# The last stage of a MetaFormer layer on Trainium2: larger load pieces, four load buffers, and the sum divided over three engines

## The chip, the cores and the metric

The kernel runs on 1 core of one Trainium2 chip. The metric is the device time of one execution in microseconds (us). It is the median of several runs; the profile is one further execution, with its own time.

## What is computed

The reference is one layer of a MetaFormer in fp32. A deformable 3x3 convolution with batch normalisation and ReLU is added to the input. Each of the 18,432 pixels is then a token of 256 channels; it is normalised and goes to the two best of eight experts, whose results, weighted by two gates, are added to it. Cut to what matters here:

```python
def _moe(tokens, router_w, w1, b1, w2, b2):
    probs = jax.nn.softmax(tokens @ router_w.T, axis=-1)
    rw, re = jax.lax.top_k(probs, 2)
    rw = rw / jnp.maximum(rw.sum(-1, keepdims=True), 1e-12)
    combine = jnp.zeros((N, E)).at[jnp.arange(N)[:, None], re].set(rw)
    out = tokens
    for e in range(E):
        h = jax.nn.gelu(tokens @ w1[e] + b1[e], approximate=False)
        out = out + combine[:, e:e + 1] * (h @ w2[e] + b2[e])
    return out

t = _to_tokens(x)
t = t + _L0_ffn_ref(_ln_t(t), ...)
x = _from_tokens(t, x)
```

## The kernel before, in words

Five stages follow each other, each with its own loops on every engine, tied together by semaphores.

1. Normalisation over channels, the convolution of the offsets, and a table in memory with a 4 KB row (four corners of 256 channels) for each place.
2. The gather: 1,296 indirect loads on POOL's queue fetch 128 table rows each into `patch` (line 492); VectorE blends the corners (line 817), TensorE transposes and multiplies (lines 1209 and 1222).
3. The router, in groups of 512 tokens. `base` (128 partitions x 144 tiles x 256, in SBUF) keeps the token plus its normalised form, `gates` its two weights. `token_at` holds for each token the row of `results` to which an expert's answer belongs; VectorE copies it into the token's row (line 923), and POOL scatters the rows to the experts' places in memory (line 503). ScalarE's scaling of line 632 opens the router's step, VectorE's add of line 874 follows it.
4. The experts: 80 blocks of 512 rows. SP loads rows (`xrow`, line 441) and weights (`wexp`, line 445); TensorE transposes the rows (line 1317) and runs two layers (lines 1326 and 1336); VectorE adds the bias into `yrow` (line 1060) once the scatter that used this half of `yrow` one block earlier has landed (line 1059); POOL scatters `yrow` to `results`, 1 KB a row, two instructions for each half block (line 520).
5. The last stage, which the change rebuilds. `results` holds the first experts' answers to all tokens and then the second experts'. It works on 36 groups of 512 tokens, four tiles of 128 each. SP waits until every scatter has landed (line 455), then loads for each group the two sets of answers into `ygot` (line 459; 512 KB a load, 512 pieces of 1 KB, as token t x 128 + p goes to partition p). There are two buffers. VectorE copies the group's gates (line 1109), multiplies the four tiles of first answers by their gate and adds `base` (line 1119), waits for these results, and does the same with the four tiles of second answers. TensorE transposes the sums (line 1366, eight passes for four tiles x two halves of the channels) into PSUM, ScalarE copies them to `res` (line 708, one copy of 128x1024), SP stores `res` (line 464; 512 KB, 256 pieces of 2 KB).

SP's order in the last stage is: load two groups; then for each group wait for `summed` (VectorE done), load the group after next, wait for `res_ready` (ScalarE done), store. All loads and stores of SP go through one queue. VectorE's, TensorE's and ScalarE's loops take the groups in order; ScalarE waits for the store of two groups ago (`res_out`) before it overwrites `res`, TensorE waits for `res_ready` of two groups ago before it overwrites PSUM.

Of the kernel before, what the change touches and what calls it, by code (L numbers as in the profile page):

```python
# [16 lines left out]
F32 = mybir.dt.float32  # L17
# [3 lines left out]
ALU = mybir.AluOpType  # L21
ACT = mybir.ActivationFunctionType
AX_X = mybir.AxisListType.X

P = 128
B, C, H, W = 2, 256, 96, 96
HW = H * W
N = B * HW
HALVES = C // P
# [10 lines left out]
TILES = N // P  # L40
# [17 lines left out]
MG = 512  # L58
MT = MG // P
MGROUPS = N // MG  # L60
TOP = 2
DEPTH = 6
TOKBUF = 6
BLOCK = 512
BLOCKS = TOP * N // BLOCK + EXPERTS
# [2 lines left out]
WPACK = B1_AT + HALVES  # L68
HB = BLOCK // 2
HJ = HB // P  # L70

LN_C_EPS, LN_T_EPS, BN_EPS = 1e-6, 1e-5, 1e-5


def inside_loop(i):

    return not isinstance(i, int)


def build_metaformer(nc, x, w_off, b_off, w_dcn, b_dcn, gamma, beta, router, experts,  # L80
# [9 lines left out]
    results = nc.dram_tensor("results", [BLOCKS * BLOCK + TOP * N, C], F32).ap()  # L90
    patches = table.rearrange("(r e) (k c) -> r e k c", e=ENT, k=CORNERS)

    with ExitStack() as ctx:
        def sb(name, shape, dt=F32, scope=ctx):
            return scope.enter_context(nc.sbuf_tensor(name, shape, dt))

        def sem(name):
            return ctx.enter_context(nc.semaphore(name))


        ident = sb("ident", [P, P])
# [9 lines left out]
        token_at = sb("token_at", [P, TILES])  # L111
        row_at = sb("row_at", [P, 2, HJ])
        rws = sb("rws", [P, HALVES, EXPERTS])
# [10 lines left out]
        rowat = sb("rowat", [P, EXPERTS])  # L124
        limit = sb("limit", [P, EXPERTS])
        free = sb("free", [P, 1])


        s12 = ExitStack()
# [40 lines left out]
        base = sb("base", [P, N // P, C], F32, s3)  # L170
        gates = sb("gates", [P, N // P, TOP], F32, s3)
# [43 lines left out]
        se = ExitStack()  # L215
# [4 lines left out]
        b1s = wexp[:, :, B1_AT:]  # L220
        xrow = sb("xrow", [P, 2, HJ, ROW], F32, se)
        has_token = sb("has_token", [P, 2, HJ], F32, se)
        row_no = sb("row_no", [P, 2, HJ], F32, se)
        second = sb("second", [P, 2, HJ], F32, se)
        dest = sb("dest", [P, 2, HJ], F32, se)
        dest_i = sb("dest_i", [P, 2, 2, HJ], I32, se)
# [3 lines left out]
        yrow = sb("yrow", [P, 2, HJ, C], F32, sy)  # L230
        sy.close()

        ygot = sb("ygot", [P, 2, TOP * MT, C], F32, se)
        gate_now = sb("gate_now", [P, 2, MT, TOP], F32, se)
        fin = sb("fin", [P, 2, MT, C], F32, se)
        res = sb("res", [P, 2, HALVES, MG], F32, se)
        se.close()
        s3.close()

        banks = ctx.enter_context(nc.psum_tensor("banks", [P, 8, 512], F32))  # L240
# [24 lines left out]
        f_ps = [banks[:, 2 * s:2 * s + 2, :] for s in range(2)]  # L265
# [79 lines left out]
        dest_done = sem("dest_done")  # L345
        y_out = [sem(f"y_out{u}") for u in range(2)]

        gates_staged = sem("gates_staged")
        fetched = [sem(f"fetched{s}") for s in range(2)]
        dve_sum = sem("dve_sum")  # L350
        summed = sem("summed")
        sum_transposed = sem("sum_transposed")
        res_ready = sem("res_ready")
        res_out = [sem(f"res_out{s}") for s in range(2)]
        AHEAD = 2
# [3 lines left out]
        with nc.Block() as block:  # L359
# [3 lines left out]
            def _(sp):  # L363
# [90 lines left out]
                for u in range(2):  # L454
                    sp.wait_ge(y_out[u], 16 * HJ * BLOCKS)

                def load_results(g, s):
                    for a in range(TOP):
                        sp.dma_start(ygot[:, s, a * MT:(a + 1) * MT], results[bass.ds(BLOCKS * BLOCK + a * N + g * MG, MG), :]
                                     .rearrange("(t p) c -> p t c", p=P)).then_inc(fetched[s], 16)  # L460

                def store_sums(g, s):
                    sp.wait_ge(res_ready, g + 1 + AHEAD)
                    sp.dma_start(out[:, :, bass.ds(g * MG, MG)], res[:, s]).then_inc(res_out[s], 16)

                for s in range(2):
                    load_results(s, s)
                with sp.Fori(0, MGROUPS // 2 - 1) as q:
                    for s in range(2):
                        sp.wait_ge(summed, 2 * q + s + 1 + AHEAD)  # L470
                        load_results(2 * q + s + 2, s)
                        store_sums(2 * q + s, s)
                for s in range(2):
                    store_sums(MGROUPS - 2 + s, s)
                for s in range(2):
                    sp.wait_ge(res_out[s], 16 * (MGROUPS // 2))

# [47 lines left out]
            def _(act):  # L525
# [165 lines left out]
                with act.Fori(0, BLOCKS // 2) as q:  # L691
                    for s in range(2):
                        for u in range(2):
# [3 lines left out]
                            for m in range(HALVES):  # L697
                                last = nc.scalar.activation(hid[:, u, m], h_ps[u][:, m], ACT.Gelu, bias=b1s[:, s, m:m + 1])  # L698
                            last.then_inc(gelu_done, 1)


                act.sem_inc(res_ready, AHEAD)

                def result(g, s):
                    act.wait_ge(sum_transposed, g + 1 + AHEAD)
                    if inside_loop(g) or g >= 2:
                        act.wait_ge(res_out[s], g // 2 * 16)
                    nc.scalar.activation(res[:, s], f_ps[s], ACT.Copy).then_inc(res_ready, 1)

                for g in range(2):  # L710
                    result(g, g)
                with act.Fori(1, MGROUPS // 2) as q:
                    for s in range(2):
                        result(2 * q + s, s)


            @block.vector
            def _(dve):
# [5 lines left out]
                for h in range(HALVES):  # L724
# [4 lines left out]
                    last = nc.vector.memset(cols[:, :, W + 1:WP], 0.0)  # L729
# [113 lines left out]
                def link3(ins):  # L843
                    n3[0] += 1
                    ins.then_inc(dve3, 1)
                    dve.wait_ge(dve3, n3[0])

                dve.wait_ge(bnst_done, SGROUPS)
                for m in range(HALVES):
                    last = nc.vector.bn_aggr(bnmv[:, m], stats[:, m].rearrange("p g s -> p (g s)"))  # L850
# [8 lines left out]
                nc.vector.memset(ones16[:], 1.0)  # L859
                nc.vector.tensor_copy(before16[:], before[:])  # L860
                nc.vector.memset(free[:], float(EXPERTS * BLOCK))
                link3(nc.vector.tensor_scalar(limit[:], rowat[:], float(BLOCK), None, ALU.add))

                def statistics(i, s, x1, stats, logits, tokens):
# [240 lines left out]
                expert_block(BLOCKS - 1, 1, False)  # L1105


                def stage_gates(g, s):
                    nc.vector.tensor_copy(gate_now[:, s].rearrange("p t a -> p (t a)"),
                                          gates[:, bass.ds(g * MT, MT), :].rearrange("p t a -> p (t a)")).then_inc(gates_staged, 1)  # L1110

                def add_results(g, s):
                    dve.wait_ge(gates_staged, g + 1)
                    dve.wait_ge(fetched[s], (g // 2 + 1) * (16 * TOP))
                    dve.wait_ge(sum_transposed, g + 1)
                    for a in range(TOP):
                        for t in range(MT):
                            src = base[:, bass.ds(g * MT + t, 1), :].rearrange("p t c -> p (t c)") if a == 0 else fin[:, s, t]
                            last = nc.vector.scalar_tensor_tensor(fin[:, s, t], ygot[:, s, a * MT + t],  # L1119
                                                                  gate_now[:, s, t, a:a + 1], src, ALU.mult, ALU.add)  # L1120
                        if a == 0:
                            last.then_inc(dve_sum, 1)
                            dve.wait_ge(dve_sum, g + 1)
                    last.then_inc(summed, 1)

                for s in range(2):
                    stage_gates(s, s)
                dve.sem_inc(summed, AHEAD)
                with dve.Fori(0, MGROUPS // 2 - 1) as q:
                    for s in range(2):  # L1130
                        add_results(2 * q + s, s)
                        dve.wait_ge(summed, 2 * q + s + 1 + AHEAD)
                        stage_gates(2 * q + s + 2, s)
                for s in range(2):
                    add_results(MGROUPS - 2 + s, s)


            @block.tensor
            def _(pe):
# [216 lines left out]
                expert_block(BLOCKS - 1, 1, False)  # L1356


                pe.sem_inc(sum_transposed, AHEAD)
                with pe.Fori(0, MGROUPS // 2) as q:  # L1360
                    for s in range(2):
                        pe.wait_ge(summed, 2 * q + s + 1 + AHEAD)
                        pe.wait_ge(res_ready, 2 * q + s + 1)
                        for t in range(MT):
                            for h in range(HALVES):
                                last = nc.tensor.transpose(f_ps[s][:, h, t * P:(t + 1) * P], fin[:, s, t, h * P:(h + 1) * P], ident[:])  # L1366
                        last.then_inc(sum_transposed, 1)


# ---- launch: one core. The host lays the arrays out by partition and adds constants of the shapes.  # L1370
# [54 lines left out]
```

## Time and profile before

| what | us |
|---|---|
| runs shown, median of 3 (3540.07 to 3546.07) | 3543.22 |
| profiled execution, its own time | 3545.43 |
| its span, first to last instruction | 3543.6 |
| mean granted TensorE clock over the span | 0.911 |
| first load of the last stage (line 459) | 3347.3 |

The span is cut into 40 equal slices in the page's second part. There the DMA engines move 402 to 409 GB/s all through the gather, some 215 GB/s in the expert stage, and 308 and 278 GB/s in the last two slices, which hold the last stage. A line of the profile names the engine, the line of the code, and the tiles as out<-in; a bracket behind a timeline row gives the engine's idle time ahead of it and what ended it.

### The profile page before, as it was taken

The page shows a single profiled execution, that of the slowest core. Times are in us where ns is not written, and L with a number is a line of the kernel's source. Part 1 is how long each engine was busy: PE and PEld are TensorE (multiplying, and loading weights), DVE is VectorE, ACT ScalarE, POOL GpSimd, SP SyncE. Part 2 cuts the span into 40 slices and gives each one's busy share as a digit, 9 for nine tenths or more (in the row PEclk, how much of TensorE's full clock was granted, in tenths as well). Part 3 has the DMA queues.
Part 4 walks back from the last instruction along what each step waited for, and adds up shares of the span by engine and source line. Part 5 has one row for each costly group of instructions (what it writes and reads, how often), then busy time and mean ns, then how long its engine had stood idle before and what let it go on. Part 6 is the DMA issues. An engine that isn't in the chain of part 4 may idle for free.

```text
span 3543.6 us, 53827 instructions
## 1 busy us (share of the span) xinstructions
PE 2887.7 (81%) x14049; PEld 2146.1 (61%) x14049; DVE 2606.8 (74%) x8120; ACT 1625.0 (46%) x3209; POOL 1818.5 (51%) x1908
## 2 busy tenths in 40 slices
PE   2888869999999999999999998565545999999733
PEld 2555547666666666666666666333324888888632
DVE  2555499999999999999999998676772444444466
ACT  0333335555555555555555555666651222222211
POOL 0000067767676667777667674276675444444300
PEclk9999989999999999999999999666667999999855
DMA  5888779999999999999999997455534777776698
GB/s 176 243 243 245 217 308 409 409 409 409 409 409 409 407 408 407 406 405 404 403 405 405 404 405 282 147 180 180 167 133 155 216 215 216 214 214 213 197 308 278
DMA packets 423817, 1069.36 MB, mean 302 GB/s; under 512 B 45896, under 2 KB 169928, under 8 KB 423500
## 3 DMA queue, kind: packets, MB, share of 16 engines
q0 software_dynamic: 215808, 759.59, 54.3%
q1 hardware_dynamic: 207820, 307.63, 29.0%
q8 instruction: 73, 1.20, 0.1%
q14 instruction: 116, 0.95, 0.1%
HBM read 872.23 MB, written 194.81 MB: 301 GB/s over the span
## 4 chain that ended last, share of the span: by engine, by line
DMA 46%; PE 19%; DVE 13%; issue 8%; ACT 5%; POOL 5%; SPq 4%; DVEq 0%; ACTq 0%; POOLq 0%
DMA patch<-patch_table,index 38%; PE banks L1336 8%; PE banks L1326 6%; DVE banks L817 4%; DMA xin<-in_x 3%; POOL patch_table L503 3%; DMA ygot<-results 3%; SPq L396 2%; DVE blend L817 2%; POOL patch L492 2%; DMA patch_table<-tok,to_row 2%; DVE fin L1119 1%; PE banks L1317 1%; ACT banks L591 1%; PE banks L1148 1%
## 5 line engine op out<-in xcount | busy, mean ns | idle before, releaser
L492 POOL DMA_INDIRECT patch<-patch_table,index x1296 | 1215.9, 938 | 963.3 <-DVE bnmv L831 459.4
L1222 PE MATMUL banks<-samp,wdcn 128*128 128x256 f32 x5184 | 1227.6, 380 | 0.0
L817 DVE SCALAR_TENSOR_TENSOR banks<-patch,weight,banks 128x256 f32<-128x256 f32 x2592 | 1119.5, 483 | 103.3 <-ACT banks L591 61.8
L1222 PEld LDWEIGHTS banks<-samp,wdcn 128*128 128x128 f32 x5184 | 935.9, 191 | 100.5
L591 ACT ACTIVATE banks<-patch,weight 128x256 f32<-128x256 f32 x1296 | 615.9, 478 | 706.1 <-DMA patch<-patch_table,index 466.8
L1209 PE MATMUL banks<-ident,blend 128*128 128x128 f32 x2592 | 478.8, 294 | 160.8 <-DVE blend L817 127.7
L817 DVE SCALAR_TENSOR_TENSOR blend<-patch,weight,banks 128x256 f32<-128x256 f32 x1296 | 560.8, 474 | 0.0
L1209 PEld LDWEIGHTS banks<-ident,blend 128*128 128x128 f32 x2592 | 262.0, 141 | 471.9 <-issue 359.4
L520 POOL DMA_INDIRECT results<-yrow,dest_i x320 | 307.0, 959 | 346.5 <-DVE yrow L1060 269.6
L503 POOL DMA_INDIRECT patch_table<-tok,to_row x288 | 295.4, 1026 | 217.2 <-DVE to_row L998 134.3
L598 ACT ACTIVATE samp<-banks 128x512 f32<-128x512 f32 x648 | 375.3, 579 | 47.3 <-PE banks L1222 46.8
L1336 PE MATMUL banks<-wexp,hid 128*128 128x256 f32 x1280 | 307.0, 382 | 4.9
L1326 PE MATMUL banks<-xT,wexp 128*128 128x256 f32 x1280 | 292.3, 382 | 1.7 <-DMA wexp<-in_experts 1.7
L1326 PEld LDWEIGHTS banks<-xT,wexp 128*128 128x128 f32 x1280 | 245.1, 192 | 36.1 <-issue 2.1
L1336 PEld LDWEIGHTS banks<-wexp,hid 128*128 128x128 f32 x1280 | 230.5, 190 | 39.6 <-ACT hid L698 14.1
L698 ACT ACTIVATE hid<-banks,wexp 128x256 f32<-128x256 f32 x320 | 129.9, 473 | 246.7 <-PE banks L1326 246.2
L1060 DVE TENSOR_TENSOR yrow<-banks,wexp 128x512 f32<-128x512 f32 x160 | 110.6, 691 | 167.2 <-PE banks L1336 164.2
L1168 PE MATMUL banks<-xpad,woff 128*96 (+1 forms) x576 | 218.4, 533 | 8.4 <-ACT zsh L547 8.4
L1053 DVE COPY xT<-banks 128x512 f32<-128x512 f32 x160 | 109.6, 685 | 137.6 <-PE banks L1317 137.6
L738 DVE BATCH_NORM_STATS2 lnst<-banks 96x6 f32<-96x256 f32 x192 | 68.2, 414 | 165.9 <-PE banks L1148 165.9
L1366 PE MATMUL banks<-ident,fin 128*128 128x128 f32 x288 | 70.7, 427 | 126.9 <-DVE fin L1119 126.9
L698 ACT ACT_TABLE_LOAD x40 | 51.3, 1283 | 264.2 <-PE banks L1326 264.2
(158 smaller groups left out, 2420.5 us busy)
## 6 DMA issues: line engine op xcount, KB each, us to landing
patch_table<-xn SPq DMA_DIRECT2D x192, 384.0 KB, 4.9
wexp<-in_experts SPq DMA_DIRECT2D x80, 641.0 KB, 4.2
xrow<-patch_table SPq DMA_DIRECT2D x160, 258.0 KB, 2.8
ygot<-results SPq DMA_DIRECT2D x72, 512.0 KB, 5.0
patch<-patch_table,index POOLq DMA_INDIRECT x1296, 20.2
xin<-in_x SPq DMA_DIRECT2D x48, 384.0 KB, 5.4
conv_result<-cres SPq DMA_DIRECT2D x36, 512.0 KB
co<-conv_result SPq DMA_DIRECT2D x36, 512.0 KB
```

The costliest lines, as they stand in the source:

```text
L492: pool.indirect_dma_start(patch[:, n % SLOTS, :], None, table, bass.IndirectOffsetOnAxis(ap=index[:, tile, k:k + 1], axis=0),).then_inc(ga ...
L503: pool.indirect_dma_start(rows, bass.IndirectOffsetOnAxis(ap=to_row[:, q, a * MT + t:a * MT + t + 1], axis=0), tok[:, q, t, :], None).then ...
L520: pool.indirect_dma_start(results, bass.IndirectOffsetOnAxis(ap=dest_i[:, s, u, j:j + 1], axis=0), yrow[:, u, j], None).then_inc(y_out[u], 16)
L591: nc.scalar.activation(acc_ps[n % ACCS], patch[:, n % SLOTS, 0:C], ACT.Copy, scale=weight[:, tile, k, 0:1]).then_inc(prod_done, 1)
L598: nc.scalar.activation(samp[:, t % 2], st_ps[t % 2], ACT.Copy).then_inc(samp_ready, 1)
L698: last = nc.scalar.activation(hid[:, u, m], h_ps[u][:, m], ACT.Gelu, bias=b1s[:, s, m:m + 1])
L817: ins = nc.vector.scalar_tensor_tensor(blend[:, t % 2, j] if c == CORNERS - 1 else acc, patch[:, n % SLOTS, c * C:(c + 1) * C], weight[:, ...
L1168: last = nc.tensor.matmul(z_ps, woff[:, h, dy].rearrange("p b j -> p (b j)"), xpad[:, h, bass.ds((row + dy) * WP, ROWS * WP)], start=(dy = ...
L1209: last = nc.tensor.transpose(st_ps[t % 2][:, h, j * P:(j + 1) * P], blend[:, t % 2, j, h * P:(h + 1) * P], ident[:])
L1222: last = nc.tensor.matmul(cv_ps[g % 2][:, m], wdcn[:, h, k, m * P:(m + 1) * P], samp[:, t % 2, h], start=(k == 0 and h == 0 and m == 0), s ...
L1326: last = nc.tensor.matmul(h_ps[u][:, m], w1s[:, s, h, m * P:(m + 1) * P], xT[:, u, h], start=(h == 0), stop=(h == HALVES - 1))
L1336: last = nc.tensor.matmul(y_ps[u][:, j], hid[:, u, h, j * P:(j + 1) * P], w2s[:, s, h], start=(h == 0), stop=(h == HALVES - 1))
```

## The change

Two constants are new: FETCHES = 4 (load buffers) and BY_PE = 2 (tiles of a group whose second answer goes by ScalarE and TensorE). Loads: `token_at` is changed once, ahead of the router, by five small VectorE instructions, so that row g x 512 + p x 4 + t of `results` belongs to token g x 512 + t x 128 + p. A partition's four tokens of a group then stand next to each other, and a load has 128 pieces of 4 KB. There are four buffers instead of two, and SP loads group g+4 when TensorE is done with group g.

The sum: VectorE adds `gate x first answer + base` for all four tiles, in place in `ygot`, but `gate x second answer` only for tiles 2 and 3. For tiles 0 and 1 ScalarE multiplies the second answer by its gate, in place, and TensorE transposes both parts into the same PSUM region, the second accumulating onto the first. TensorE so has 12 passes a group instead of eight. The copy of the gates and the tile `fin` are gone, and the hardware loops are written out.

```diff
+        triple_p = sb("triple_p", [P, 1])
...
+        ygot = sb("ygot", [P, FETCHES, TOP * MT, C], F32, sf)
+        res = sb("res", [P, 2, HALVES, MG], F32, sf)
...
-                        sp.dma_start(ygot[:, s, a * MT:(a + 1) * MT], results[bass.ds(BLOCKS * BLOCK + a * N + g * MG, MG), :]
-                                     .rearrange("(t p) c -> p t c", p=P)).then_inc(fetched[s], 16)
+                        sp.dma_start(ygot[:, g % FETCHES, a * MT:(a + 1) * MT], results[BLOCKS * BLOCK + a * N + g * MG:BLOCKS * BLOCK + a * N + (g + 1) * MG, :]
+                                     .rearrange("(p t) c -> p t c", p=P)).then_inc(fetched[g % FETCHES], 16)
...
+                for g in range(FETCHES):
+                    load_results(g)
+                for g in range(MGROUPS):
+                    if g + FETCHES < MGROUPS:
+                        sp.wait_ge(sum_transposed, g + 1)
+                        load_results(g + FETCHES)
+                    store_sums(g)
...
+                def scale_seconds(g):
+                    s = g % FETCHES
+                    act.wait_ge(fetched[s], (g // FETCHES + 1) * (16 * TOP))
+                    for t in range(BY_PE):
+                        last = nc.scalar.activation(ygot[:, s, MT + t], ygot[:, s, MT + t], ACT.Copy,
+                                                    scale=gates[:, g * MT + t, 1:2])
+                    last.then_inc(seconds_scaled, 1)
...
+                for g in range(MGROUPS):
+                    scale_seconds(g)
+                    if g >= 1:
+                        result(g - 1)
+                result(MGROUPS - 1)
...
+                link3(nc.vector.tensor_scalar(triple_p[:], token_at[:, 0:1], -float(BLOCKS * BLOCK), 3.0, ALU.add, ALU.mult))
+                for t in range(MT):
+                    link3(nc.vector.tensor_scalar(token_at[:, t:TILES:MT], token_at[:, t:TILES:MT], triple_p[:, 0:1],
+                                                  -float((P - 1) * t), ALU.add, ALU.add))
...
+                    for t in list(range(BY_PE, MT)) + list(range(BY_PE)):
+                        last = nc.vector.scalar_tensor_tensor(ygot[:, s, t], ygot[:, s, t], gates[:, g * MT + t, 0:1],
+                                                              base[:, g * MT + t], ALU.mult, ALU.add)
+                    last.then_inc(firsts_added, 1)
+                    dve.wait_ge(firsts_added, g + 1)
+                    for t in range(BY_PE, MT):
+                        last = nc.vector.scalar_tensor_tensor(ygot[:, s, t], ygot[:, s, MT + t], gates[:, g * MT + t, 1:2],
+                                                              ygot[:, s, t], ALU.mult, ALU.add)
+                    last.then_inc(summed, 1)
...
+                    if g >= 2:
+                        pe.wait_ge(res_ready, g - 1)
+                    pe.wait_ge(seconds_scaled, g + 1)
+                    pe.wait_ge(firsts_added, g + 1)
+                    for h in range(HALVES):
+                        for t in range(BY_PE):
+                            for a in range(TOP):
+                                nc.tensor.matmul(f_ps[g % 2][:, h, t * P:(t + 1) * P], ygot[:, s, a * MT + t, h * P:(h + 1) * P], ident[:],
+                                                 is_transpose=True, start=(t == 0 and a == 0), stop=(a == TOP - 1), skip_group_check=True)
+                    pe.wait_ge(summed, g + 1)
+                    for h in range(HALVES):
+                        for t in range(BY_PE, MT):
+                            last = nc.tensor.matmul(f_ps[g % 2][:, h, t * P:(t + 1) * P], ygot[:, s, t, h * P:(h + 1) * P], ident[:],
+                                                    is_transpose=True, start=False, stop=True, skip_group_check=True)
+                    last.then_inc(sum_transposed, 1)
```

## Rows read from the trace of the kernel before

**Rows 1.** windows of the gather and of the last stage: length, busy us by engine, PEclk, DMA share, GB/s

```profile
500.00:2200.00 1700.00, 1567.81 (x7680) 1160.09 (x7678) 1597.42 (x3980) 980.78 (x2060) 1184.81 (x1266) 1.00 1.01 403
...
3365.00:3505.00 140.00, 54.12 (x221) 43.44 (x222) 96.73 (x248) 27.63 (x27) 0.00 (x0) 0.50 0.93 309
```

**Rows 2.** groups of instructions by line from 3330 us to the end

```profile
L1119 DVE SCALAR_TENSOR_TENSOR fin<-ygot,gate_now,base 128x256 f32<-128x256 f32 x144 | 60.2, 479 | 59.6 <-DMA ygot<-results 52.7 <-PE banks L1366 5.5 <-issue 1.3
...
L1109 DVE COPY gate_now<-gates 128x8 f32 (+1 forms) x36 | 6.0, 171 | 7.6 <-DVE fin L1119 7.6
```

**Rows 3.** timeline of one group in the last stage: start, us, engine and line

```profile
3367.59 1.67 DVE L1119 SCALAR_TENSOR_TENSOR fin<-ygot,gate_now,base 128x256 f32<-128x256 f32 x4 [0.47 <-DMA ygot<-results]
...
3369.29 1.67 DVE L1119 SCALAR_TENSOR_TENSOR fin<-ygot,gate_now,fin 128x256 f32<-128x256 f32 x4
...
3371.09 1.96 PE L1366 MATMUL banks<-ident,fin 128*128 128x128 f32 x8 [2.35 <-DVE fin L1119]
...
3373.22 1.02 ACT L708 ACTIVATE res<-banks 128x1024 f32<-128x1024 f32 x1 [3.29 <-PE banks L1366]
```

**Rows 4.** SP's timeline in the last stage: the first loads, group 3's, group 35's

```profile
3347.32 10.62 SPq L459 DMA_DIRECT2D ygot<-results  x6
...
3361.27 1.15 SPq L459 DMA_DIRECT2D ygot<-results  x2
...
3525.30 1.02 SPq L459 DMA_DIRECT2D ygot<-results  x2
```

**Rows 5.** DMA queue and landing times, 3365 to 3505 us

```profile
q1 hardware_dynamic: 36478, 43.25, 92.5%
...
ygot<-results SPq DMA_DIRECT2D x56, 512.0 KB, 5.0
```

**Rows 6.** DMA rate in 40 slices of 0.5 us, 3400 to 3420 us

```profile
GB/s 332 358 393 412 395 295 141 289 367 297 344 381 375 404 418 209 88 199 365 350 377 387 369 393 365 217 205 344 336 348 371 391 422 401 303 145 207 317 264 301
```

**Rows 7.** DMA in the gather, 1000 to 1010 us

```profile
DMA packets 1122, 4.08 MB, mean 408 GB/s; under 512 B 125, under 2 KB 125, under 8 KB 1122
```

**Rows 8.** DMA rate in 40 slices of 0.2 us, 3348 to 3356 us, loads alone

```profile
GB/s 0 15 113 159 72 159 148 210 200 159 266 328 369 399 379 384 389 394 369 369 348 353 333 374 379 364 379 343 343 384 348 343 343 317 266 215 133 82 0 0
```

**Rows 9.** DMA in the expert stage, 2900 to 3330 us

```profile
DMA packets 33551, 91.82 MB, mean 214 GB/s; under 512 B 6011, under 2 KB 6011, under 8 KB 33551
...
q1 hardware_dynamic: 23264, 63.74, 53.7%
...
xrow<-patch_table SPq DMA_DIRECT2D x107, 258.0 KB, 2.8
```

**Rows 10.** DMA of the last two stores alone, 3536 to 3544 us

```profile
q1 hardware_dynamic: 544, 1.05, 34.8%
...
out_y<-res SPq DMA_DIRECT2D x1, 512.0 KB, 3.1
```

**Rows 11.** ScalarE's in-place scaling ahead of the router, line 632

```profile
L632 ACT ACTIVATE co<-co,bnbias,bnscale x72: 797/798/814, 2215.9 to 2608.1; 128x512 f32<-128x512 f32 x72
```

**Rows 12.** timeline of the expert stage, TensorE

```profile
3002.25 0.60 PE L1317 MATMUL banks<-ident,xrow 128*128 128x128 f32 x4
...
3006.59 3.62 PE L1326 MATMUL banks<-xT,wexp 128*128 128x256 f32 x16
```

**Rows 13.** timeline between the convolution and the router, VectorE

```profile
2217.54 1.23 DVE L874 TENSOR_TENSOR co<-co,xx 128x1024 f32<-128x1024 f32 x1 [4.19 <-ACT co L632]
```

**Rows 14.** the stores of line 464 in the last stage

```profile
L464 SPq DMA_DIRECT2D out_y<-res x36: 545/564/686, 3360.1 to 3540.1; - x36
```

**Rows 15.** expert stage: who waited for the scatter, its landing, and the timeline

```profile
  DVE yrow L1060: 3.0, 2
...
DMA to landing us min/median/max: 2.4/3.6/4.9
...
3010.01 0.96 POOL L520 DMA_INDIRECT results<-yrow,dest_i  x1 [0.30 <-issue]
...
3014.97 0.69 DVE L1060 TENSOR_TENSOR yrow<-banks,wexp 128x512 f32<-128x512 f32 x1 [0.78 <-PE banks L1336]
```

More of the change, by code:

```diff
@@ L70 @@
 HJ = HB // P
+FETCHES = 4
+BY_PE = 2
 LN_C_EPS, LN_T_EPS, BN_EPS = 1e-6, 1e-5, 1e-5
@@ L231, in build_metaformer @@
         sy.close()
[L233 to L236, printed above, removed]
         se.close()
+        sf = ExitStack()
+        ygot = sb("ygot", [P, FETCHES, TOP * MT, C], F32, sf)
+        res = sb("res", [P, 2, HALVES, MG], F32, sf)
+        sf.close()
         s3.close()
@@ L346, in build_metaformer @@
         y_out = [sem(f"y_out{u}") for u in range(2)]
-        gates_staged = sem("gates_staged")
-        fetched = [sem(f"fetched{s}") for s in range(2)]
-        dve_sum = sem("dve_sum")
+        fetched = [sem(f"fetched{s}") for s in range(FETCHES)]
+        firsts_added = sem("firsts_added")
+        seconds_scaled = sem("seconds_scaled")
         summed = sem("summed")
@@ L455, in _, with load_results, store_sums @@
                     sp.wait_ge(y_out[u], 16 * HJ * BLOCKS)
-                def load_results(g, s):
+                def load_results(g):
                     for a in range(TOP):
-                        sp.dma_start(ygot[:, s, a * MT:(a + 1) * MT], results[bass.ds(BLOCKS * BLOCK + a * N + g * MG, MG), :]
-                                     .rearrange("(t p) c -> p t c", p=P)).then_inc(fetched[s], 16)
[L462 to L474, printed above, removed]
+                        sp.dma_start(ygot[:, g % FETCHES, a * MT:(a + 1) * MT], results[BLOCKS * BLOCK + a * N + g * MG:BLOCKS * BLOCK + a * N + (g + 1) * MG, :]
+                                     .rearrange("(p t) c -> p t c", p=P)).then_inc(fetched[g % FETCHES], 16)
+                def store_sums(g):
+                    sp.wait_ge(res_ready, g + 1)
+                    sp.dma_start(out[:, :, g * MG:(g + 1) * MG], res[:, g % 2]).then_inc(res_out[g % 2], 16)
+                for g in range(FETCHES):
[5 more added lines that the diff above has]
+                    store_sums(g)
                 for s in range(2):
@@ L699, in _, with result @@
                             last.then_inc(gelu_done, 1)
[L702 to L714, printed above, removed]
+                def scale_seconds(g):
[5 more added lines that the diff above has]
+                    last.then_inc(seconds_scaled, 1)
+                def result(g):
+                    act.wait_ge(sum_transposed, g + 1)
+                    if g >= 2:
+                        act.wait_ge(res_out[g % 2], g // 2 * 16)
+                    nc.scalar.activation(res[:, g % 2], f_ps[g % 2], ACT.Copy).then_inc(res_ready, 1)
+                for g in range(MGROUPS):
[3 more added lines that the diff above has]
+                result(MGROUPS - 1)
             @block.vector
@@ L1105, in _ @@
                 expert_block(BLOCKS - 1, 1, False)
[L1108 to L1123, printed above, removed]
-                    last.then_inc(summed, 1)
@@ L1126, in _, with add_results @@
[L1126 to L1135, printed above, removed]
+                def add_results(g):
+                    s = g % FETCHES
+                    dve.wait_ge(fetched[s], (g // FETCHES + 1) * (16 * TOP))
+                    for t in list(range(BY_PE, MT)) + list(range(BY_PE)):
[6 more added lines that the diff above has]
+                                                              ygot[:, s, t], ALU.mult, ALU.add)
+                    last.then_inc(summed, 1)
@@ L1138, in _ @@
+                for g in range(MGROUPS):
+                    add_results(g)
             @block.tensor
@@ L1356, in _, with sums_to_channels @@
                 expert_block(BLOCKS - 1, 1, False)
[L1359 to L1367, printed above, removed]
+                def sums_to_channels(g):
+                    s = g % FETCHES
+                    if g >= 2:
+                        pe.wait_ge(res_ready, g - 1)
[12 more added lines that the diff above has]
+                    last.then_inc(sum_transposed, 1)
+                for g in range(MGROUPS):
+                    sums_to_channels(g)
 def kernel(x, L0_conv_w_off, L0_conv_b_off, L0_conv_w_dcn, L0_conv_b_dcn, L0_conv_gamma, L0_conv_beta,
```

## The prediction, made before the changed kernel was run

> **What bounds the kernel now.** I read the windows first, to see which stages are limited by what. In the gather of the convolution the 16 DMA engines are fully busy and move 403 GB/s; in the last stage they are busy 0.93 of the time but move only 309 GB/s, and TensorE stands at its 1.2 GHz level (granted clock 0.50) [rows 1]. The groups of instructions by line say who waits there: VectorE's first add of a group idles 59.6 us in all, 52.7 of it for the loads [rows 2]. The timeline of one group shows that no engine is full: eight adds (1.67 + 1.67 us), eight transposes (1.96), one copy of 1.02 us [rows 3]. SP's timeline gives the pace: loads of group 3 go out at 3361.27 and those of group 35 at 3525.30, so 164.0 us for 32 groups, 5.13 us each [rows 4]. A group moves 1 MB in and 0.5 MB out, 1.573 MB. One queue carries it, at 92.5% of the engines' time, and a load lands 5.0 us after issue [rows 5]; a finer look shows rates up to 418 GB/s broken by dips to 141, 88, 205 and 145, 5 us apart [rows 6]. With two load buffers the next load is issued only when VectorE is done, so the queue runs dry and fills again. The stage is bound by transfers: by their 1 KB pieces and by the dips. It starts at 3347.3 (first load) and ends at the span's end, 3543.6: 196 us.
>
> **The change, part by part.**
>
> *Pieces.* A load now is 128 pieces of 4 KB where it was 512 of 1 KB. The gather moves 4 KB rows into one partition each, the same shape: 408 GB/s [rows 7]. So 1 MB takes 2.57 us. Loads of 1 KB pieces alone, at the stage's start, run at 333 to 399 GB/s once they flow [rows 8], some 2.85 us. So this part is worth only some 0.3 us a group. That SP's queue doesn't cut a 4 KB piece can be read in the expert stage: 107 loads of token rows, two a block, are 53.5 blocks in 430 us (8.04 us each) and 23,264 packets, 435 a block; 48 are the short ones of three transfers (6,011 short ones in all are 112 a block, 16 for each of seven transfers), 256 are token rows, and 128 are left for 128 weight rows of 5,128 bytes, one packet each [rows 9].
>
> *Stores* stay 2 KB pieces. At the end of the kernel two stores run alone: 34.8% of 16 engines over 8 us is 44.5 engine-us for 512 pieces, 87 ns each, or 1.39 us a store [rows 10].
>
> *Four buffers and where the load is issued.* Loads and stores that never starve cost 2.57 + 1.39 = 3.96 us a group. Bounds: all of it at 408 GB/s is 3.85; the present share-corrected cost is 0.925 x 5.13 = 4.74. Today's sum of parts is 2.85 + 1.39 = 4.24, so 0.5 us of the 4.74 is slow restarting after dips. I take 4.05: with three groups in hand the queue is never empty, as in the gather, whose row is the nearest; 0.09 stays for the change between loads and stores, which no row shows alone.
>
> A rule speaks against this. The trace shows 408 GB/s from memory into SBUF in the gather [rows 7]. The Trainium skill (DMA: Bandwidth & Descriptors, Where 436 GB/s comes from) says that about 358 GB/s of memory bandwidth per core limits transfers between memory and SBUF; by it a group would take 1.573 MB / 358 GB/s = 4.39 us. The gather exceeds that figure, so the sum goes by the row.
>
> *Engines, to see that none takes over at 4.05 us.* VectorE: six adds instead of eight; four take 1.67 us, two some 0.9, and the wait for its own results between them 0.03 (3367.59 + 1.67 to 3369.29) [rows 3], so 2.6. The gate copies (36 x 171 ns) [rows 2] go away; they lay in its idle time. ScalarE: two scalings from SBUF to SBUF added. The nearest row, 128x512 in place with scale, takes 0.80 us [rows 11]; so each is between 0.40 and 0.80, I take 0.5, and with the copy 1.02 + 1.0 + waits it is 2.2 us, at most 2.8. TensorE: 12 passes instead of 8, 8 in 1.96 us [rows 3], so 2.95. Whether an accumulating transpose costs more is not in the trace. In the expert stage 16 accumulating matmuls of 256 columns take 3.62 us, 226 ns each or 0.88 ns a column, and four plain transposes of 128 columns 0.60 us, 150 ns or 1.17 a column [rows 12]. So accumulating is not the dearer form there; I take the present 0.245, with twice that as the bound.
>
> *New waits.* ScalarE is in order: its copy of group g waits for the store of g-2 to land, which now lies behind up to three loads in the same queue; the scaling of g+2, and TensorE behind it, queue behind that copy. SP's first load goes out at 3347.3 and data flow from 3348.2 [rows 4, 8]: 0.9 us. The lone store lands 3.1 us after issue [rows 10]: 0.9, 1.39 of data, and so 0.8 until it counts as landed. From the end of store g-2's data to the first data of store g there are then 0.8 + 1.3 (wait and copy) + 0.9 = 3.0 us; in between the queue holds two loads and one store, 2.57 + 1.39 + 2.57 = 6.5 us. So the wait will show up as ScalarE waiting for stores, and costs nothing as long as 6.5 > 3.0; without a queue in front it would be a bound of 3.0 + 1.39 us for two groups. SP waits for TensorE instead of VectorE before a load, some 2 to 5 us later in the group's life; four buffers (16 us) cover that.
>
> *The order of tokens.* VectorE gets five tiny instructions ahead of the router; they fall in its 4.19 us wait for the first normalised tile [rows 13] and cost nothing; without that cover it would be 5 x 0.17, as the gate copy of similar size [rows 2], about 0.9 us. The scatter of the expert stage writes the same 1 KB rows to other addresses: taken as 0, bounded below. One new tile of 4 bytes a partition may shift later ones in SBUF; no row has a price for that, either way; I take 0.
>
> *The sum.* The first loads move 0.25 MB in their first 2 us [rows 8], 0.6 us' worth, so full flow counts from 3349.4. 36 x 4.05 = 145.8 us of transfers; five stores (7.0) come after the last load, which so has its data at 3349.4 + 145.8 - 7.0 = 3488.2. Then: landing 0.8, first adds 1.8, 12 passes 3.1, copy 1.2, and the last store from issue to the end, 3540.1 to 3543.6 [rows 14], with 0.2 before it, 3.7. That is 10.6: end at 3498.8, 44.8 us before now. The profiled execution took 3545.43, 1.83 over its span and 2.2 above the median of 3543.22; taken off the median, 3498.4, in round numbers 3498.
>
> **The rivals.**
> 1. *Transfers stay slower when loads and stores alternate.* For it: the 0.5 us between the parts and the 4.74. Against: the dips account for it. If all of it stays: 3.96 + 0.5 = 4.46 us, 36 x 0.41 = 15 us more, 3513; if nothing is gained but the dips' idle time, 4.74, 3523. Chance 0.17.
> 2. *A limit of the memory below the gather's rate*, 4.39 us a group, 3510. Against: 403 GB/s over 1700 us in the gather [rows 1]. Chance 0.05. (The Trainium skill's rule above, DMA: Bandwidth & Descriptors, would act so.)
> 3. *TensorE becomes the bound*: accumulating passes at twice the price, 8 x 0.49 + 4 x 0.245 = 4.9 us, 36 x 0.85 = 31 us more, 3529. Against: rows 12. Chance 0.06.
> 4. *Slower: the scatter.* Neighbouring tokens' rows now lie 4 KB apart, not 1 KB. If a scatter lands later than VectorE needs its buffer back, all 80 blocks wait. It lands 3.6 us after issue; the last one of a block goes out at 3010.01 and the add that reuses its buffer starts at 3014.97 [rows 15], a slack of 1.4 us; in 430 us VectorE waits twice, 3.0 us in all. From a growth of 1.4 + 44.8/80 = 2.0 us on (3.6 to 5.6) the kernel is slower; at 6.0 by 80 x 1.0 - 45 = 35 us, 3578. Against: each row is a piece of 1 KB as before, and an expert's rows were already scattered. Chance 0.03.
> 5. *It doesn't do what it says*: the load stays tied to the chain of a group (issue, landing, adds, transposes), so the queue runs dry as today: 5.1 us, about 3540. Against: a load needs 5 us, and there are four buffers. Chance 0.03.
>
> **How the numbers follow.** My forecast, 3.85 to 4.3 us a group (3491 to 3507), has 0.66. With rivals 2 and the near half of 1 the range holds 0.8: 3489 to 3516. The low end is 3491 with 2 us for the tail. 0.2% is 7 us, about what can be told from no change. Faster than 3536: forecast and rivals 1 to 3, 0.94; within: 0.03; slower: 0.03.
>
> **What would show it.** In the changed profile: SP's loads 4.0 to 4.1 us apart; DMA share of the last stage 0.97 or more at about 390 GB/s, without the dips; 27,648 fewer packets on the queue (about 180,170); ScalarE's copy waiting for stores; VectorE some 65% busy in the stage; landing times of loads up, to 8 us and more, as they queue. Wrong would be: the gather, router or expert stage longer by over 2 us; TensorE continuously busy in the last stage; a share near 1 at 330 to 360 GB/s (rivals 1, 2), or dips that remain (rival 5).

## The result, and the profile after

The changed kernel takes 3451.28 us (median of 4, 3447.55 to 3453.99) against 3543.05 before: a ratio of 0.9739, 95% interval 0.9727 to 0.9751. It is faster by 92 us, twice the 45 forecast, and the time lies below the range of 3489 to 3516.

Two places gave the time. SP's timeline of the changed kernel shows the first, the last stage (line 463 holds the loads):

```profile
3306.13 10.45 SPq L463 DMA_DIRECT2D ygot<-results  x10
...
3319.66 0.87 SPq L463 DMA_DIRECT2D ygot<-results  x2
...
3432.85 1.41 SPq L463 DMA_DIRECT2D ygot<-results  x2
```

From the first load to the span's end (3451.3) it is 145.2 us, where it was 196.3 [rows 4]. Groups 5 to 35 go out 113.2 / 30 = 3.77 us apart; before it was 5.13. The second is that the stage starts 41.2 us earlier, 3306.1 instead of 3347.3, although nothing ahead of it was meant to change. The gather's loads are line 494 (line 492 before). From its first load to its last (the two times in us in the row) it took 1718.9 us in the kernel before and takes 1680.6 after:

```profile
L492 POOL DMA_INDIRECT patch<-patch_table,index x1296: 932/937/1434, 459.8 to 2178.7; - x186
```

```profile
L494 POOL DMA_INDIRECT patch<-patch_table,index x1296: 932/937/1429, 456.7 to 2137.3; - x186
```

So 38.3 of the 41.2 us are the gather's. The rest lies ahead of it: its first load goes out 3.1 us earlier, and over all runs that start lies between 453.6 and 464.1 us without a pattern. The gather's DMA summary after, over 1000 to 1010 us, answers to [rows 7]:

```profile
DMA packets 1137, 4.16 MB, mean 416 GB/s; under 512 B 127, under 2 KB 127, under 8 KB 1134
```

Over 100 us (1000 to 1100) it is 418 GB/s after and 409 before: the same kind of packets, 2.2% faster.

In the last stage the windows (length, busy us by engine, clock, DMA share, GB/s) now show full DMA engines [rows 1], and the rate in slices of 0.5 us, 3360 to 3380 us, has no dips left [rows 6]:

```profile
3360.00:3420.00 60.00, 33.05 (x192) 28.57 (x192) 40.45 (x96) 28.59 (x49) 0.00 (x0) 0.76 1.03 415
```

```profile
GB/s 406 410 459 414 414 406 414 389 418 430 418 385 414 430 385 406 438 414 406 447 426 393 393 426 393 455 422 426 393 401 414 422 430 426 401 414 418 397 406 447
```

One group of it in the timeline, against [rows 3]:

```profile
3363.18 1.02 ACT L716 ACTIVATE res<-banks 128x1024 f32<-128x1024 f32 x1 [1.95 <-DMA out_y<-res]
...
3364.10 0.90 ACT L708 ACTIVATE ygot<-ygot,gates 128x256 f32<-128x256 f32 x2
...
3365.09 1.94 PE L1369 MATMUL banks<-ident,ygot 128*128 128x128 f32 x8 [0.97 <-ACT res L716]
3365.61 1.67 DVE L1126 SCALAR_TENSOR_TENSOR ygot<-ygot,gates,base 128x256 f32<-128x256 f32 x4 [1.17 <-DMA ygot<-results]
...
3366.82 1.06 PE L1374 MATMUL banks<-ident,ygot 128*128 128x128 f32 x4
...
3367.32 0.88 DVE L1131 SCALAR_TENSOR_TENSOR ygot<-ygot,gates 128x256 f32<-128x256 f32 x2
```

ScalarE's copy waits for the store of two groups ago, and TensorE behind ScalarE; VectorE works 2.55 us of 3.77. The longest waits of the stage (us in all, times, longest) say the same:

```profile
PEld banks L1369 <- ACT res L716: 66.5, 32, 3.9
ACT res L716 <- DMA out_y<-res: 66.3, 33, 3.8
DVE ygot L1126 <- DMA ygot<-results: 50.0, 33, 10.3
```

### The profile page after: what moved, and what is told of

The parts are those of the page before. It is cut to its first block, busy times and chain, and to the rows that moved or that the text cites. A ratio compares the mean times of both kernels' runs of the same rounds, so it can differ in the third digit from the quotient of the medians.

```text
span 3451.3 us, 53340 instructions
## 1 busy us (share of the span) xinstructions
PE 2875.0 (83%) x14193; PEld 2153.0 (62%) x14193; DVE 2567.7 (74%) x8017; ACT 1652.6 (48%) x3281; POOL 1819.7 (53%) x1908
## 3 DMA queue, kind: packets, MB, share of 16 engines
q1 hardware_dynamic: 180172, 307.63, 29.0%
## 4 chain that ended last, share of the span: by engine, by line
DMA 37%; PE 19%; DVE 18%; issue 9%; POOL 9%; ACT 5%; SPq 4%; DVEq 0%; ACTq 0%; POOLq 0%
DMA patch<-patch_table,index 27%; PE banks L1337 8%; DVE banks L825 7%; PE banks L1327 6%; POOL patch L494 5%; DVE blend L825 4%; DMA xin<-in_x 4%; POOL patch_table L505 3%; DMA out_y<-res 3%; SPq L400 2%; DMA patch_table<-tok,to_row 2%; PE banks L1318 2%; DVE xn L761 1%; PE banks L1149 1%; ACT hid L700 1%
## 5 line engine op out<-in xcount | busy, mean ns | idle before, releaser
L1169 PE MATMUL banks<-xpad,woff 128*96 (+1 forms) x576 | 211.2, 519 | 8.2 <-ACT zsh L549 8.2
L1169 PEld LDWEIGHTS banks<-xpad,woff 128*96 128x96 f32 x576 | 97.0, 174 | 99.0 <-issue 98.9
```

What stands on the lines that cost most here:

```text
L1169: last = nc.tensor.matmul(z_ps, woff[:, h, dy].rearrange("p b j -> p (b j)"), xpad[:, h, bass.ds((row + dy) * WP, ROWS * WP)], start=(dy = ...
```

## The experiments

The gather was the open question. Every tile starts at a multiple of 32 bytes in a partition, one behind the other, so `triple_p` moved all later tiles by 32. `patch` lies behind `wdcn` (18,432 bytes), `index` (5,184) and `weight` (20,736), which begin at 23,456 in the kernel before: 23,456 + 44,352 = 67,808. After it is 67,840. These places are worked out from the declarations, and take the first tile to start at 16,512, which no trace shows; the distances between the kernels don't hang on that. Four kernels took this apart, three of them the kernel before with nothing but a shift.

**e1_pad_only**, the shift alone:

```diff
         free = sb("free", [P, 1])
+        pad = sb("pad", [P, 1])
```

> The kernel before with one unused tile of 4 bytes a partition behind free, at triple_p's place, and nothing else. It moves every later tile by 32 bytes: the gather's patch starts at 67,840 bytes, a multiple of 64, where it was 67,808, 32 above one. Theory A (the gain ahead of the last stage is the place of patch in SBUF): the gather's loads run at 416 to 418 GB/s instead of 408, its last load goes out some 38 us earlier, and the time is 3500 to 3510; the last stage stays at 196 us or loses a few us, as ygot goes off a multiple of 64. Theory B (it comes from the order of the tokens, the written-out loops or the freed descriptors): 3543.

Measured: 3504.27 against 3546.19 in the same comparison, ratio 0.9889 (0.9872 to 0.9905). The gather has 418 GB/s and 1680.4 us; the last stage 196.4 us, as before. Theory A holds so far:

```profile
L493 POOL DMA_INDIRECT patch<-patch_table,index x1296: 932/937/1432, 459.4 to 2139.8; - x186
```

**e2_no_shift**, all of the change but the shift:

```diff
-        triple_p = sb("triple_p", [P, 1])
...
         unused = sb("unused", [P, EXPERTS], F32, sa)
+        triple_p = sb("triple_p", [P, 1], F32, sa)
```

> The changed kernel with triple_p laid at the end of the router's tiles, where it moves no other tile: patch is back at 67,808, and ygot starts 32 above a multiple of 64. All the rest of the change is in. Theory A: the gather falls back to 408 GB/s and takes some 38 us longer; the last stage's loads lose their 2% as well, 3.85 to 3.9 us a group instead of 3.78, 2.5 to 4 us in all: 3490 to 3497. Theory B: 3451. The prediction's sum, which took 0 for the shift, would be met by this kernel within some 7 us of 3498.

Measured: 3498.1, ratio 0.9863 (0.9843 to 0.9882). The gather is back:

```profile
L494 POOL DMA_INDIRECT patch<-patch_table,index x1296: 932/937/1433, 458.8 to 2177.3; - x186
```

1718.5 us, with the new order of the tokens and the loops written out: they have no part in the gather. The last stage keeps its 144.8 us (3350.26 to 3495.1), so the 2.5 to 4 us that theory A expected it to lose didn't come. The two kernels add up: 41.9 us of e1 and 48.1 of e2 are 90.0, against 92.

**e3_pad_two** and **e4_pad_three** have two and three such tiles, which shift by 64 and 96 bytes.

> The kernel before with two unused tiles of 4 bytes a partition, a shift of 64 bytes: patch starts at 67,872, again 32 above a multiple of 64. Theory A (a multiple of 64 is what counts): 408 GB/s, about 3543. Rival A2 (any move away from the old place, or out of a conflict with another tile, helps): 416 GB/s, 3500 to 3510.

> The kernel before with three unused tiles, a shift of 96 bytes: patch starts at 67,904, a multiple of 64 but not of 128. Theory A with 64: 416 to 418 GB/s, 3500 to 3510. Rival A3 (a multiple of 128 or 256 is needed, as with 67,840): 408 GB/s, about 3543.

Measured, one run each: 3553.69 and 3541.15, both at 409 GB/s, 1719.6 and 1718.4 us for the gather. The gather of e3 came out as theory A had it (the time is 10 us above, most of it behind the gather; one run doesn't say why). That of e4 did not: a multiple of 64 isn't enough. Theory A, as far as it named 64, fell; 67,840 is also a multiple of 256 (265 x 256), and the next three kernels asked for that.

**e9_patch_only**, **e10_patch_128** and **e11_patch_512** put unused bytes directly ahead of `patch`, so that no tile of another stage moves (n is 8, 40 and 72, for 32, 160 and 288 bytes):

```diff
+        pad = sb("pad", [P, n], F32, s2)
         patch = sb("patch", [P, SLOTS, PATCH], F32, s2)
```

> The kernel before with 32 unused bytes a partition directly ahead of patch: patch starts at 67,840, as in the changed kernel, while index, weight and all tiles of the other stages lie as before. Theory A (the start of patch alone makes the gather faster): 418 GB/s, first to last gather load 1,681 us instead of 1,719, 3502 to 3510 in all. Rival A4 (one of the tiles ahead of it, or the tables of the first stage): 409 GB/s, 3546.

> The kernel before with 160 unused bytes ahead of patch, which starts at 67,968, 128 above a multiple of 256. So far 0 above gives 418 GB/s and 32, 64 and 224 above give 409. Theory F (a 4 KB row that doesn't start on a multiple of 256 costs one piece more): 409 GB/s, 1,719 us, 3543 to 3548. Rival: 128 is enough: 418 GB/s, 3505. By the Trainium skill (DMA: Bandwidth & Descriptors, How a descriptor splits into AXI transactions) theory F would hold, since it lets transactions start at multiples of 256 bytes.

> The kernel before with 288 unused bytes ahead of patch, which starts at 68,096, a multiple of 512 (67,840 is one of 256 alone). Theory F: nothing more than 256 is wanted: 418 GB/s, 1,681 us, about 3505. Rival: each doubling brings more: above 418 GB/s, below 3495.

Measured: e9 3501.81, ratio 0.9886 (0.9868 to 0.9904); e10 3538.87, ratio 0.9990 (0.9979 to 1.0002); e11 3501.35 (one run). The rows of e9, e10 and e11, in this order:

```profile
L493 POOL DMA_INDIRECT patch<-patch_table,index x1296: 932/937/1433, 464.1 to 2144.4; - x186
```

```profile
L493 POOL DMA_INDIRECT patch<-patch_table,index x1296: 932/937/1432, 461.7 to 2178.6; - x186
```

```profile
L493 POOL DMA_INDIRECT patch<-patch_table,index x1296: 932/937/1432, 459.3 to 2140.1; - x186
```

1680.3, 1716.9 and 1680.8 us. All together:

| start of `patch` | above a multiple of 256 | gather, GB/s | first to last load, us |
|---|---|---|---|
| 67,808 (before, e2) | 224 | 409 | 1718.9, 1718.5 |
| 67,840 (after, e1, e9) | 0 | 418 | 1680.6, 1680.4, 1680.3 |
| 67,872 (e3) | 32 | 409 | 1719.6 |
| 67,904 (e4) | 64 | 409 | 1718.4 |
| 67,968 (e10) | 128 | 410 | 1716.9 |
| 68,096 (e11) | 0 | 418 | 1680.8 |

So the gather is fast at two places 256 bytes apart, and slow at 32 below the first and at 32, 64 and 128 above it. By the rates, a 4 KB row at a fast place costs 16 x 4096 / 418 GB/s = 156.8 ns of an engine, at a slow one about 160.2 (estimates). The packets show that it is these rows themselves, and not `blend`, `samp` or `cres`, which move together with `patch`: from 500 to 2100 us a 4 KB packet on POOL's queue takes 160.0 ns in the mean after and in e1, e9 and e11, and 163.4 to 163.6 before and in e2, e3, e4 and e10.

By the Trainium skill (DMA: Bandwidth & Descriptors, How a descriptor splits into AXI transactions) a transaction starts at a multiple of 256 bytes, and when a descriptor starts elsewhere the bytes from the multiple below up to its start are fetched unused. The trace agrees in that 256 is the step, here for the place that is written, where that account is of what is fetched. It differs in the size: by the page's way of counting, an estimate, 4 KB from 32 above would take 129 beats of 32 bytes instead of 128 and from 224 above 135, 0.8% and 5.5% more; measured it is 2.2% for each.

The other experiments divide the last stage's 51 us.

**e5_two_buffers**:

```diff
-FETCHES = 4
+FETCHES = 2
```

> The changed kernel with two load buffers instead of four (4 KB pieces and the divided sum stay; patch stays at 67,840). Theory A (the last stage gains because the queue never runs dry): a load waits for the chain landing, adds 1.8, 12 passes 3.0, then 4 to 5 us until it has landed: 9 to 10 us for two groups, 4.6 to 5.1 us each, the last stage 172 to 190 us against 145, 3478 to 3496 in all. Rival C (the larger pieces bring it): 3.8 to 4.0 us a group, 3451 to 3460.

Measured: 3516.35, ratio 0.9920 (0.9901 to 0.9938); the last stage takes 200.6 us (3311.73 to 3512.3), more than expected and no less than before the change (193.2 to 200.7 us in the kernels that keep the old last stage). Its rate, 3400 to 3420 us, in slices of 0.5 us:

```profile
GB/s 381 393 275 25 49 197 377 295 377 328 229 393 381 385 148 127 262 336 279 328 361 381 356 234 201 188 307 377 414 377 295 180 123 320 393 365 45 29 119 156
```

Dips to 25 GB/s. A buffer's circle takes 2 x 5.43 = 10.86 us, longer than before, since TensorE frees it and no longer VectorE: from the first add of a group to the next load it is 4.64 us (3401.26 to 3405.90), in the kernel before 3.58 (3403.24 to 3406.82). Large pieces are worth nothing here with two buffers freed so late; two buffers with large pieces in the old order were not tried.

**e6_small_pieces**:

```diff
-                                     .rearrange("(p t) c -> p t c", p=P)).then_inc(fetched[g % FETCHES], 16)
+                                     .rearrange("(t p) c -> p t c", p=P)).then_inc(fetched[g % FETCHES], 16)
...
-                link3(nc.vector.tensor_scalar(triple_p[:], token_at[:, 0:1], -float(BLOCKS * BLOCK), 3.0, ALU.add, ALU.mult))
-                for t in range(MT):
-                    link3(nc.vector.tensor_scalar(token_at[:, t:TILES:MT], token_at[:, t:TILES:MT], triple_p[:, 0:1],
-                                                  -float((P - 1) * t), ALU.add, ALU.add))
```

> The changed kernel with pieces of 1 KB again: the loads and the order of the tokens are those of before (the five instructions are gone, the tile stays so that nothing moves). Theory A: the queue stays full, and 1 KB pieces cost the 0.3 us a group of the prediction: 4.0 to 4.3 us a group, the last stage 153 to 163 us, 3459 to 3470. Rival C: back to 5.1 us a group, 3500.

Measured: 3465.0, ratio 0.9776 (0.9758 to 0.9794); the last stage takes 157.9 us (3302.63 to 3460.5). Its DMA in 3360 to 3380 us:

```profile
DMA packets 6393, 7.61 MB, mean 381 GB/s; under 512 B 240, under 2 KB 5113, under 8 KB 6393
...
q1 hardware_dynamic: 6393, 7.61, 107.8%
```

Full, at 381 GB/s instead of 415. So four buffers, with the divided sum, bring 196.3 - 157.9 = 38.4 us with the old pieces, and the pieces 12.7 on top, 0.35 us a group. The 38.4 is known to some 4 us, as the old stage spreads.

**e7_vector_all**:

```diff
-BY_PE = 2
+BY_PE = 0
...
-                    scale_seconds(g)
...
-                    pe.wait_ge(seconds_scaled, g + 1)
-                    pe.wait_ge(firsts_added, g + 1)
...
-                                                    is_transpose=True, start=False, stop=True, skip_group_check=True)
+                                                    is_transpose=True, start=(t == 0), stop=True, skip_group_check=True)
```

> The changed kernel with BY_PE = 0: VectorE adds all eight, ScalarE scales nothing, TensorE has eight plain transposes. Theory A (transfers bound the stage): VectorE needs 8 x 0.42 + 0.2 = 3.5 us, still under 3.78, so the time stays within 5 us of 3451. Rival D (the division of the sum is part of the gain): VectorE's 3.5 us and the hand-over to TensorE no longer fit, 4.0 us a group or more, 3459 and up.

Measured: 3454.43, ratio 0.9748 (0.9729 to 0.9768); last stage 145.8 us. The windows show VectorE at 88% (52.80 of 60 us), and the same transfers:

```profile
3360.00:3420.00 60.00, 31.05 (x128) 25.10 (x128) 52.80 (x127) 16.39 (x16) 0.00 (x0) 0.50 1.03 415
```

With four buffers the division of the sum over three engines brings nothing that can be told from noise, since the transfers bound the stage. So the 38.4 us of e6 are put down to the buffers, though the undivided sum was run with large pieces alone.

**e8_aligned_last**:

```diff
+        pad = sb("pad", [P, 16], F32, sf)
         ygot = sb("ygot", [P, FETCHES, TOP * MT, C], F32, sf)
```

> The changed kernel with 64 more bytes ahead of ygot, which then starts at a multiple of 256 (173,312), as res does; in the changed kernel they start 192 above one. Theory E (a 4 KB piece that starts off a multiple of 256 costs 3.5 ns more, as 409 against 418 GB/s in the gather say): 256 x 3.5 / 16 = 0.055 us less for the loads of a group and up to as much for the stores, 3.67 to 3.73 us a group, 2 to 4 us in all, 3447 to 3449. Rival: SP's queue doesn't have this cost, as the last stage moves 415 GB/s from a start 192 above: 3.78 us a group, 3451.

Measured: 3453.54, ratio 0.9746 (0.9722 to 0.9770); last stage 144.9 us, 415 GB/s. Theory E fell for the last stage: SP's loads and stores there run no faster from a multiple of 256. Their packets say the same: a 4 KB load takes 159.3 ns in the mean at 192 above one (after, 3335 to 3435 us) and 159.1 here (3340 to 3435 us).

**e12_three_buffers**:

```diff
-FETCHES = 4
+FETCHES = 3
```

> The changed kernel with three load buffers. With two, a group took 5.42 us, so a load's whole circle (issue, landing, adds, transposes, next issue) is 10.8 us at TensorE's 1.2 GHz level. Theory A: three buffers make that 3.6 us a group, just under the 3.78 of the transfers; with the waiting in the queue on top it gives 3.8 to 4.0 us, the last stage 146 to 153 us, 3451 to 3460. Rival (the circle grows with the queue, so that three are clearly short): 4.2 us or more, 160 us, 3467 and up.

Measured: 3462.5, ratio 0.9767 (0.9743 to 0.9791), above the 3451 to 3460 expected; the last stage takes 154.7 us, the loads of groups 4 to 35 going out 123.3 / 31 = 3.98 us apart, and the rate falls to 385 GB/s:

```profile
3360.00:3420.00 60.00, 31.02 (x177) 26.68 (x178) 38.30 (x90) 29.00 (x45) 0.00 (x0) 0.74 1.01 385
```

Three buffers are almost enough. The engines are busy at 1.01 all the same: some packets take longer. Over 100 us, 235 of 6,344 loads of 4 KB took more than 200 ns, in the changed kernel 6 of 6,782, and in e5, over 150 us, 1,042 of 7,175. So a DMA share near 1 doesn't show that the queue is long enough. An estimate of the circle without waiting in the queue, 10.86 / 3 = 3.6 us a group, is near to the 3.77 of the transfers; that this is why the packets slow down is not shown.

## Why the prediction was wrong

- **The step that failed**: "One new tile of 4 bytes a partition may shift later ones in SBUF; no row has a price for that, either way; I take 0." It is worth 38 us in the gather (e1, e2, e9). The range had no room for it, and the rivals no such case. That it could count was within reach: the gather is full by [rows 1], so any cost of its rows is paid in all of the 1296 loads, and the start of `patch` can be worked out from the declarations. Its size stood in no row. The kernel with all of the change but this shift (e2) takes 3498.1 us, where the forecast was 3498; that it is so near is luck. Its last stage was 6.7 us shorter than forecast, it started 2.9 us later than in the profile before, and its runs spread from 3489.55 to 3500.84.
- **What bounds the last stage** was right: transfers, and their dips. Four buffers close the dips (e5, e6, e7), some 38.4 of 51.1 us; three close most of them (e12).
- **The price of a group** was mis-sized: 4.05 us were taken (2.57 + 1.39 + 0.09), 3.77 measured. All three terms were too dear. The 408 GB/s of [rows 7] for loads was the rate of a gather that paid for its start, and SP's queue doesn't pay it (e2, e8). The 1.39 us for a store came from stores that ran alone [rows 10]. In the changed kernel's full queue (3335 to 3435 us) a 4 KB piece takes 159.3 ns and a 2 KB piece 84.2: 256 of each on 16 engines are 2.55 + 1.35 = 3.90 us, and as packet times there add up to 1.03 of the engines' time, 3.78 us a group. This agrees with 1.573 MB at 415 GB/s, 3.79 us, and leaves nothing for the change between loads and stores. The stage was forecast at 151.5 us (3347.3 to 3498.8) and took 145.2: the transfers were 36 x 0.26 = 9.4 us shorter, start and end 8.8 us instead of 5.7. What remains is the same way as the large error, but 6 us only.
- **The pieces**: 0.3 us a group forecast, 0.35 measured (e6). That SP's queue doesn't cut a 4 KB piece: 180,172 packets on it after, some 180,170 forecast.
- **The engines**: ScalarE's scaling took 0.90 us for two, 0.5 each forecast. TensorE's eight passes for the tiles of two parts, four of which add to an earlier one, took 1.94 us at the 1.2 GHz level (granted clock 0.50 from 3365 to 3367 us), as eight plain ones did (1.96) [rows 3], so the accumulating costs nothing here, and rival 3 fell. VectorE is busy 40.45 of 60 us, 67%, where some 65% was forecast. The wait of ScalarE for stores came, 66.3 us in all; with the transfers at 415 GB/s next to it, it cost them nothing.
- **The landing of the loads** was forecast at 8 us and more; it is 7.3 in the median; a queue of as many groups is shorter in time.
- **Rivals 1 and 2** fell: loads and stores mixed run at 415 GB/s. This is above the 358 that the Trainium skill (DMA: Bandwidth & Descriptors, Where 436 GB/s comes from) gives as a core's limit between memory and SBUF; the measurement decides here, in a case with one core at work. **Rival 4**, the scatter, fell: between the last gather load and the first load of the last stage there are 1168.8 us after and 1168.6 before (1164.8 to 1173.0 in the other runs, so that the two are so near says no more than that). **Rival 5** fell with four buffers; e5 shows its mechanism with two.

## What to carry to other kernels

A tile that is added or taken away moves every tile behind it: work out where the buffers of a stage with full DMA queues start, and where indirect loads fill them, try a multiple of 256 bytes before anything else, as 32 unused bytes were here worth nearly as much as a rebuilt stage. Where a stage's rate has dips, give the queue more buffers first and larger pieces after; here larger pieces with two buffers gained nothing (e5). Moving work between engines brought nothing here, where no engine was the bound (e7).

## What had not been expected of the hardware

The penalty of the gather doesn't depend on how far the start lies above a multiple of 256, at the four distances tried (about 2.2% at 32, 64, 128 and 224), and it is seen for POOL's indirect loads of 4 KB rows, but not for SP's loads of 4 KB pieces: 415 GB/s at 192 above (after) and at 0 (e8). The runs don't say why the two differ. TensorE's granted clock in the last stage rose from 0.50 (1.2 GHz) to a mean of 0.76 in the changed kernel, with stretches at 1.2 and at 2.4 GHz in turn and with transposes alone to do, 12 in 3.77 us where it had 8 in 5.13; with eight in 3.78 us (e7) it stays at 0.50. It moved no end, since TensorE wasn't the bound at either level.
